# Delta rule: the RMS factor moved into the gate, both value heads projected in one accumulation, and the second chunk's projection placed in the next head's turn

## The diff under test

The RMS factor `rr` is multiplied in by `gate` (four operations of one batch each, where there was one for the group) and no longer by `add_x`. `project_out` accumulates both value heads of a chunk in PSUM; `add_x` is then a plain addition, twice per chunk. The transposes `turn` of chunk 1 and its projection move behind pieces of the next head. The order of several other parts on TensorE, ScalarE and VectorE is changed too: on TensorE, both groups of `from_state` with qT now stand ahead of `z3`.

```diff
--- before.py
+++ after.py
779.57 1.95 PE L548 MATMUL bank<-S,qT -381,7 +381,7 779.57 1.95 PE L548 MATMUL bank<-S,qT
             def load_wo(m, par, wait):
                 if wait:
 
-                    reach(sp, out_full, (m - 1) * NG)
+                    reach(sp, out_full, (m - 1) * NC)
                 sp.dma_start(wo[par][:], wout[:, bass.ds(m * HV, HV), :]).then_inc(wo_in[par], 16)
 
             def lanes(m, par):
779.57 1.95 PE L548 MATMUL bank<-S,qT -515,7 +515,7 779.57 1.95 PE L548 MATMUL bank<-S,qT
             def turn_t(n, g, level):
 
                 if level == FIRST_LEVEL + 1 and g == 0:
-                    reach(pe, out_free, n * NG)
+                    reach(pe, out_free, n * NC)
                 if level > FIRST_LEVEL + 1 or g >= 2:
                     pe.wait_ge(wt_ready, turned_w(n, g, level) - 2)
                 if level == LEVELS - 1:
779.57 1.95 PE L548 MATMUL bank<-S,qT -584,15 +584,17 779.57 1.95 PE L548 MATMUL bank<-S,qT
                     last = nc.tensor.transpose(ps[:, b, :], Y[g][:, b, :], ident)
                 last.then_inc(g_full[g], 1)
 
-            def project_out(n, j, par, c, h):
-
-                if c == 0 and h == 0:
+            def project_out(n, j, par, c):
+
+                if c == 0:
                     pe.wait_ge(wo_in[par], 16 * (j + 1))
-                reach(pe, out_free, n * NG + c * HV + h)
-                pe.wait_ge(yT_ready[c * HV + h], n + 1)
+                reach(pe, out_free, n * NC + c)
+                for h in range(HV):
+                    pe.wait_ge(yT_ready[c * HV + h], n + 1)
                 for b in range(B):
-                    last = nc.tensor.matmul(ob[b // 2][:, b % 2, :], YT[c * HV + h][:, b, :], wo[par][:, h, :],
-                                            start=True, stop=True)
+                    for h in range(HV):
+                        last = nc.tensor.matmul(ob[b // 2][:, b % 2, :], YT[c * HV + h][:, b, :], wo[par][:, h, :],
+                                                start=(h == 0), stop=(h == HV - 1))
                 last.then_inc(out_full, 1)
 
             for tile in range(2):
779.57 1.95 PE L548 MATMUL bank<-S,qT -620,12 +622,18 779.57 1.95 PE L548 MATMUL bank<-S,qT
             def body(n, j, par, stage, stage2):
                 m, mp = n + 1, 1 - par
                 mj = j + 1 if par else j
-                if not (isinstance(n, int) and n == 0):
-                    project_out(n - 1, j, 1 - par, 1, 1)
-                if stage:
-                    for tile in range(2):
-                        for hf in range(2):
-                            piece(m, mj, mp, tile, hf)
+                former = not (isinstance(n, int) and n == 0)
+                if stage:
+                    piece(m, mj, mp, 0, 0)
+                    piece(m, mj, mp, 0, 1)
+                if former:
+                    for g in range(HV, NG):
+                        turn(n - 1, g)
+                if stage:
+                    piece(m, mj, mp, 1, 0)
+                    piece(m, mj, mp, 1, 1)
+                if former:
+                    project_out(n - 1, j, 1 - par, 1)
                 for g in range(NG):
                     first_t(n, g)
                 gates_z(n, par, 0)
779.57 1.95 PE L548 MATMUL bank<-S,qT -676,30 +684,26 779.57 1.95 PE L548 MATMUL bank<-S,qT
                     products(m, mp, "QK", 1)
                 for g in range(HV, NG):
                     from_state(n, par, g, kT)
+                for g in range(HV, NG):
+                    from_state(n, par, g, qT)
                 gates_z(n, par, 3)
                 for g in range(HV, NG):
-                    from_state(n, par, g, qT)
+                    solve(n, par, g)
                 for g in range(HV):
                     turn(n, g)
-                for g in range(HV, NG):
-                    solve(n, par, g)
                 if stage:
                     v_tokens(m, 0, 0)
-                project_out(n, j, par, 0, 0)
+                    v_tokens(m, 0, 1)
                 for g in range(HV, NG):
                     outputs(n, g)
-                if stage:
-                    v_tokens(m, 0, 1)
-                project_out(n, j, par, 0, 1)
+                project_out(n, j, par, 0)
                 if stage:
                     v_tokens(m, 1, 0)
-                for g in range(HV, NG):
-                    turn(n, g)
-                if stage:
                     v_tokens(m, 1, 1)
-                project_out(n, j, par, 1, 0)
-                if not stage:
-                    project_out(n, j, par, 1, 1)
+                else:
+                    for g in range(HV, NG):
+                        turn(n, g)
+                    project_out(n, j, par, 1)
             each_head(pe, body)
 
         @block.scalar
779.57 1.95 PE L548 MATMUL bank<-S,qT -836,9 +840,14 779.57 1.95 PE L548 MATMUL bank<-S,qT
             def body(n, j, par, stage, stage2):
                 m, mp = n + 1, 1 - par
                 if stage:
-                    for tile in range(2):
-                        for hf in range(2):
-                            keep_raw(m, mp, tile, hf)
+                    keep_raw(m, mp, 0, 0)
+                    keep_raw(m, mp, 0, 1)
+                if not (isinstance(n, int) and n == 0):
+                    for g in range(HV, NG):
+                        keep_yT(n - 1, g)
+                if stage:
+                    keep_raw(m, mp, 1, 0)
+                    keep_raw(m, mp, 1, 1)
                 for g in range(NG):
                     keep_t(n, g)
                 if stage:
779.57 1.95 PE L548 MATMUL bank<-S,qT -873,22 +882,24 779.57 1.95 PE L548 MATMUL bank<-S,qT
                     act.wait_ge(at_ready[NG - 1], m)
                     keep(m, "QK", 0, QK)
                     keep(m, "QK", 1, QK)
-                    silu(m, mp, 2)
-                gate_z(n, 3)
                 for g in range(HV):
                     squares(n, par, g)
                 for g in range(HV):
-                    keep_yT(n, g)
+                    rms(n, g)
+                if stage:
+                    silu(m, mp, 2)
+                gate_z(n, 3)
                 if stage:
                     silu(m, mp, 3)
                 for g in range(HV):
-                    rms(n, g)
+                    keep_yT(n, g)
                 for g in range(HV, NG):
                     squares(n, par, g)
                 for g in range(HV, NG):
-                    keep_yT(n, g)
-                for g in range(HV, NG):
                     rms(n, g)
+                if not stage:
+                    for g in range(HV, NG):
+                        keep_yT(n, g)
             each_head(act, body)
 
         @block.vector
779.57 1.95 PE L548 MATMUL bank<-S,qT -985,7 +996,11 779.57 1.95 PE L548 MATMUL bank<-S,qT
             def gate(n, par, g):
                 dve.wait_ge(o_ready[g], n + 1)
                 kept(n + 1, ("z1", "z3")[g // HV])
-                nc.vector.tensor_tensor(Y[g][:], O[par][g][:], sz[:, g % HV, g // HV], ALU.mult).then_inc(y_ready[g], 1)
+                dve.wait_ge(rr_step[g], 3 * n + 3)
+                for b in range(B):
+                    last = nc.vector.scalar_tensor_tensor(Y[g][:, b, :], O[par][g][:, b, :], rr[g][:, b:b + 1],
+                                                          sz[:, g % HV, g // HV, b, :], ALU.mult, ALU.mult)
+                last.then_inc(y_ready[g], 1)
 
             def keep_state(n, g):
                 dve.wait_ge(g_full[g], n * G_STEPS[0] + S_STEP)
779.57 1.95 PE L548 MATMUL bank<-S,qT -1013,15 +1028,12 779.57 1.95 PE L548 MATMUL bank<-S,qT
                 dve.wait_ge(at_ready[g], n + 1)
                 nc.vector.tensor_tensor(E[par][g][:], v3(bank[g]), per_b(egk[par], 1, g % HV), ALU.mult).then_inc(qs_ready[g], 1)
 
-            def add_x(n, c, h):
-
-                g = c * HV + h
-                dve.wait_ge(rr_step[g], 3 * n + 3)
-                dve.wait_ge(out_full, n * NG + g + 1)
-                for b in range(B):
-                    rows = x_sb[:, b * NC + c, :]
-                    last = nc.vector.scalar_tensor_tensor(rows, ob[b // 2][:, b % 2, :], rr[g][:, b:b + 1], rows,
-                                                          ALU.mult, ALU.add)
+            def add_x(n, c):
+
+                dve.wait_ge(out_full, n * NC + c + 1)
+                for i in range(2):
+                    rows = x_sb[:].rearrange("p (b c) d -> p b c d", c=NC)[:, 2 * i:2 * i + 2, c, :]
+                    last = nc.vector.tensor_tensor(rows, ob[i][:], rows, ALU.add)
                 last.then_inc(out_free, 1)
 
             for r in raw:
779.57 1.95 PE L548 MATMUL bank<-S,qT -1041,10 +1053,10 779.57 1.95 PE L548 MATMUL bank<-S,qT
 
             def body(n, j, par, stage, stage2):
                 m, mp = n + 1, 1 - par
+                if stage:
+                    convolve(m, mp, 0)
                 if not (isinstance(n, int) and n == 0):
-                    add_x(n - 1, 1, 1)
-                if stage:
```

(26 more changed lines are left out.)

## The computation

```python
qkvz = (hidden_states @ W_qkvz).reshape(Bb, Ss, NUM_K, 2 * DK + 2 * RATIO * DV)
...
def step(state, inp):
    qt, kt, vt, gt, bt = inp
    state = state * jnp.exp(gt)[..., None, None]
    pred = jnp.einsum('bhk,bhkv->bhv', kt, state)
    delta = (vt - pred) * bt[..., None]
    state = state + kt[..., None] * delta[..., None, :]
    out = jnp.einsum('bhk,bhkv->bhv', qt, state)
    return (state, out)
...
core = core.transpose(1, 0, 2, 3)
var = jnp.mean(core * core, axis=-1, keepdims=True)
core = core * jax.lax.rsqrt(var + EPS) * norm_weight * jax.nn.silu(z)
return core.reshape(Bb, Ss, VAL_DIM) @ W_out
...
x = x + _L0_attn_ref(_layernorm(x, axis=-1), ...)
```

## The kernel as it stood

| | us |
|---|---|
| time, median of three | 3180.81 |
| the profiled execution's own time | 3174.76 |
| its span in the profile | 3173.0 |
| TensorE matmuls busy, whole span | 2613.6 (82%) |
| VectorE busy, whole span | 2291.9 (72%) |
| ScalarE busy, whole span | 1876.0 (59%) |
| 60 to 1430 us: TensorE, VectorE, ScalarE, GpSimd busy | 1239.57, 886.19, 693.62, 546.04 of 1370.00 |
| same stretch: granted TensorE clock | 0.96 |

### Profiler output for the unedited kernel

One profiled execution on the slowest core, in us unless ns is written; L12 is line 12 of the kernel. 1 busy time (PEld: TensorE's weight loads), 2 busy tenths in 40 slices (PEclk: granted clock), 3 DMA queues, 4 the chain that ended last, 5 costly groups with the idle time before them and its releaser, 6 DMA issues. The chain is left out here.

```text
span 3173.0 us, 60512 instructions
## 1 busy us (share of the span) xinstructions
PE 2613.6 (82%) x20142; PEld 1758.5 (55%) x20142; DVE 2291.9 (72%) x4469; ACT 1876.0 (59%) x4047; POOL 615.1 (19%) x937
## 2 busy tenths in 40 slices
PE   4999888899989888887773588878787878788877
PEld 3777777777877777776341344434343434344444
DVE  4566666666666666664557798889898979899856
ACT  3555544455545554442442488878787878788922
POOL 1443443333443444340221000000000000000000
PEclk9999999999999999998897799989998989999979
DMA  1000000000000000100331399999998999999910
GB/s 46 7 20 21 21 22 21 21 18 21 16 10 22 21 22 21 24 8 21 75 83 40 58 202 190 195 176 196 181 193 176 195 173 200 177 199 196 202 55 12
DMA packets 981118, 282.04 MB, mean 89 GB/s; under 512 B 934452, under 2 KB 974136, under 8 KB 980024
## 3 DMA queue, kind: packets, MB, share of 16 engines
q1 hardware_dynamic: 980792, 277.81, 44.2%
HBM read 43.76 MB, written 15.08 MB: 19 GB/s over the span
## 5 line engine op out<-in xcount | busy, mean ns | idle before, releaser
L1892 DVE TENSOR_REDUCE gmax<-a_ps 128x1 f32<-128x512 f32 (+1 forms) x1664 | 1011.7, 663 | 139.4 <-PE a_ps L1823 130.5
L1879 ACT ACTIVATE prob<-e_ps,bias,a_sq 128x1024 int16<-128x1024 f32 (+1 forms) x896 | 984.9, 1114 | 201.2 <-PE e_ps L1833 118.5
L1833 PE MATMUL e_ps<-K,Q 128*128 128x512 bf16 (+1 forms) x1664 | 517.5, 387 | 120.9 <-ACT prob L1879 78.9
L1823 PE MATMUL a_ps<-K,Q 128*128 128x512 bf16 (+1 forms) x1664 | 574.6, 386 | 13.7 <-DMA a_sq<-sq_all 13.5
L907 DVE SCALAR_TENSOR_TENSOR conv<-raw,cw,conv 128x1024 f32<-128x1024 f32 x192 | 319.0, 1662 | 69.0 <-ACT conv L735 64.5
L1845 PEld LDWEIGHTS o_ps<-V,pT 128*128 128x128 f16 (+1 forms) x6528 | 228.3, 97 | 193.0 <-issue 91.2
L1833 PEld LDWEIGHTS e_ps<-K,Q 128*128 128x128 bf16 x1664 | 127.6, 99 | 350.9 <-ACT prob L1879 285.2
L1845 PE MATMUL o_ps<-V,pT 128*128 128x16 bf16 (+1 forms) x6528 | 234.9, 170 | 84.5 <-DMA pT<-prob 70.6
L1823 PEld LDWEIGHTS a_ps<-K,Q 128*128 128x128 bf16 x1664 | 164.7, 99 | 207.2 <-DVE gmax L1892 50.6
L441 PE MATMUL pj<-xnT,wk 128*128 128x512 f32 x512 | 234.5, 601 | 10.9 <-DMA wk<-in_L_attn_W_qkvz 10.7
L734 ACT COPY raw<-pj 128x512 f32<-128x512 f32 x128 | 74.8, 585 | 223.9 <-PE pj L441 223.9
(11 more groups left out here) (239 smaller groups left out, 4450.4 us busy)
## 6 DMA issues: line engine op xcount, KB each, us to landing
wk<-in_L_attn_W_qkvz SPq DMA_DIRECT2D x16, 768.0 KB, 4.6
K<-k_parts SPq DMA_DIRECT2D x16, 600.4 KB, 6.5
k_parts<-k3T SPq DMA_DIRECT2D x25, 384.0 KB, 4.3
cx<-in_ctx SPq DMA_DIRECT2D x25, 256.0 KB, 3.7
pT<-prob SPq DMA_TRANSPOSE x384, 4.0
wo<-in_L_attn_W_out SPq DMA_DIRECT2D x16, 256.0 KB, 4.9
lane_n_dram<-NT SPq DMA_DIRECT2D x256, 8.0 KB, 2.0
V<-Vq SPq DMA_DIRECT2D x16, 204.0 KB, 6.9
```

The lines of the kernel that those rows point to most:

```text
L1823: nc.tensor.matmul(a_ps[(i % UNITS + k) % ARING][:, 0:ga(k).stop - ga(k).start], Q[hp][:, t * P:(t + 1) * P], K[hp][:, ga(k)], start=True, ...
L1833: last = nc.tensor.matmul(e_ps[(i + k) % 2][:, s - lo:e - lo], Q[hp][:, t * P:(t + 1) * P], K[hp][:, s:e], start=True, stop=True)
L1879: nc.scalar.activation(prob[parity(i)][:, ge(k)], e_ps[(i + k) % 2][:, 0:ge(k).stop - ge(k).start], ACT.Exp, bias=bias[parity(i)][:, 0:1], ...
L1892: nc.vector.tensor_reduce(gmax[parity(i)][:, k:k + 1], a_ps[(i % UNITS + k) % ARING][:, 0:ga(k).stop - ga(k).start], AX_X, ALU.max).then_i ...
```

## A guess before measuring

The prediction took the chain from z3 through transfers and inversion to bound each head, with the matrix engine's own way nearly as long. Its terms, 15 - 8 + 3 + 12 = +22 us, gave 3203 us, range 3180 to 3235.

## Timing with the edit

The edit cost 1.8% of the run time.

The changed kernel takes 3243.14 us (median of four, 3226.84 to 3245.07); the kernel before, timed beside it, 3182.72 us. The ratio, worked out from all executions of both and not from the medians alone, is 1.0178, 95% interval 1.0142 to 1.0214: 57 us slower, or 60 us by the medians. The forecast was 3203 us with a range of 3180 to 3235. The profiled execution took 3242.70 us, its span is 3240.7 us.

The account below looks back on a forecast made before the run.

Parts of the forecast that it names:

- a second chain (z3, transfers, inversion, W): Sync engine's wk load waits for z3; transfers and GpSimd inversion follow, so the next head may go on 31.3 us after z3.
- 0.3 to 1.3 us of slack: Before a head's first transposes: the margin by head between the chain from z3 and the matrix engine, about 0.9 us.
- the 8.2 us per head: Between heads on the matrix engine: waits for adds into x and slow projection matmuls taken out, 4.6 + 1.7 + 1.9 us.
- TensorE's only steady waits: Delta-rule part, between a head's last gate product and the next first transposes: 4.63 and 1.75 us for adds into x.
- the chain starts 2.0 us later: Each head: the groups of S with qT, 1.95 us, now run ahead of z3, delaying its chain some 2.0 us.
- the chain keeps its length of 31.3 us: From z3 to the next head's start: 31.3 us, however early the matrix engine comes.
- the shift costs 1.1 us per head, 15 us: Later z3 less the slack, +2.0 - 0.9 = +1.1 us per head, over 14 heads +15 us.
- Half speed behind waits, 12 us: Matrix engine after waits for gates and the copy: half speed adds 0 to 2 us per head, say +12.
- the gain of 8 us: Last transition between heads: no wk load there, so the gain from the removed waits stands, about -8 us.
- The last head, 3 us back: Last head's tail: squares, root, gate, transpose, copy and projection follow each other, giving about +3 us back.
- The rival that was named: Sync transfers and inversion shrink or start early, giving half of 8.2 us in 15 heads, 3120 us; chance of faster 0.12.

## Review

### Why the kernel became slower, and why the prediction fell short

The kernel became slower because the change put the gate product z3 behind the eight-matmul groups of S with qT. The sync engine's load of wk waits for z3, and behind that load, in program order, stand the transfers that feed the inversion on GpSimd and bring its result W back; the next head begins on TensorE with transposes of W. With z3 alone put back the kernel took 3187.57 us, 0.9995 of the kernel before it ran beside; with z3 left in its new place and only the sync engine's transfers for the inversion started about 2.7 us earlier it took 3178.64 us, 1.0006. The changed kernel stands at 1.0178 (1.0142 to 1.0214).

Point by point:

- That a second chain (z3, transfers, inversion, W) ends where TensorE's waits end, with 0.3 to 1.3 us of slack, so that the 8.2 us per head which the accounts seem to promise would not come: right. TensorE waited 43.7 us for W in the changed kernel. But the chain is not the only reason. With z3 put back, TensorE waits only 4.9 us for W, and a head still gains only 1.09 us, as other waits (1.83 us for the gate, 1.21 to 2.85 us for the copy of the transposed Y) stand where the waits for the additions stood.
- That TensorE's only steady waits lie between a head's last gate product and the next first transposes: not complete. A wait of 1.72 us for VectorE stands ahead of the matmuls of R with Kt in every head, before and after the change, and so takes no part in the loss.
- That the chain starts 2.0 us later: nearly right, 2.37 us. From the start of the matmuls of the state S with kT to the load of wk 3.71 us passed before (776.06 to 779.77) and 6.08 us after (802.63 to 808.71).
- That the chain keeps its length of 31.3 us, so that the shift costs 1.1 us per head, 15 us: this is the step that failed first. In every second head the chain's inversion ran into VectorE's convolution 0, which the change puts ahead of an addition: three steps took 3.8 us together instead of 0.7, and stretches of 89.7 and 94.6 us from head to head took turns. From the load of wk to the first transfer of W the chain took 28.4 us in such a head and 24.5 us in its neighbour, against 26.0 us in the head on which the forecast was built. With the convolution moved behind the addition the slow steps were gone and the heads averaged 90.53 us against 92.30 us. That leaves 1.7 us per head over the 88.84 us of before (24 us, where 15 had been set down), and 25 us for the collision, where nothing had been. Without that run's one outlying head of 96.89 us it would be 17 and 32 us.
- Half speed behind waits, 12 us: too small. In seven of fourteen heads the first transposes took 3.3 to 3.7 us instead of 1.9, about 11 us, and in six others the first projection took 5.2 to 5.4 us instead of 3.69, about 10 us. Both are part of the 48.4 us that the fourteen heads lost.
- That in the last transition, where no wk load stands in the queue, the gain of 8 us would stand: wrong, it was a loss of 6.4 us. From the matmuls with kT to the next first transposes 35.1 us pass, where 28.8 us did. The new tail has waits of its own. TensorE's timeline there:

```profile
1457.38 0.66 PE L584 MATMUL bank<-consts,AT 128*128 128x128 f32 x4 [1.83 <-DVE AT L1001]
...
1464.60 5.22 PE L596 MATMUL ob<-wo,T 128*128 128x256 f32 x16 [2.86 <-ACT T L801]
...
1474.19 0.84 PE L584 MATMUL bank<-consts,AT 128*128 128x128 f32 x4 [3.50 <-DVE AT L1001]
...
1477.23 5.73 PE L596 MATMUL ob<-wo,YT 128*128 128x256 f32 x16 [0.87 <-ACT YT L801]
```

  The waits of 1.83 us for the gate and 2.86 us for the copy stand in other heads too. Those of 3.50 and 0.87 us stand where TensorE has projection pieces to work on in the other heads, and both projections run in part at half speed (granted clock 0.70 and 0.64).
- The last head, 3 us back: 7.8 us, by the same sequence of gate, transposes, copy and projection, with waits of 3.18 and 0.87 us.

The sum: 24 (the later chain) + 25 (the collision) + 6 + 8 (the last two heads) + 2 (the first) = 65 us, against 64.8 us in the profile up to the next part. The first two are one measured loss of 48.4 us, split by the run with the convolution moved. The forecast had 15 + 12 - 8 + 3 = 22 us. The rival that was named, the chain shrinking so that TensorE's saved waits count, did not come about by itself, but it shows what the rest of the change is worth: with z3 put back a head takes 87.75 us, 1.09 us less than before, 15 us for fourteen; the first transposes of head 0 and the last two heads take 12 us of it back (0.9, 3.8 and 7.3 us), and the time is that of the kernel before.

How much the collision alone accounts for is not settled. The slow steps lengthen the inversion by 21 us in all, the run with the convolution moved gives 17 us by the ratios and 25 us by the heads (32 us without the outlier), and moving the convolution shifts other work as well. What is settled is that both it and the waits for W go when the transfers start in time. What makes long and short heads take turns was read from the traces and not tested: in the shorter head the projection at half speed (5.21 instead of 3.69 us) holds the next projection pieces and convolution 0 back until the inversion is over.

### What to carry to other kernels

Before moving an instruction on a busy engine, look who waits for it: here a small product had a load waiting for it that itself blocked an in-order queue of unrelated transfers, so its place in TensorE's order set the start of a 31 us chain. When two chains end within a microsecond of each other, as they did here, do not count the waits taken out of one as a gain until the other is shortened; the engines of the mended chain may also start work earlier, on top of something else: check GpSimd and VectorE for overlap in the new order. And a filled wait is paid again where there is no next iteration to fill it: count the last rounds of a loop by themselves.

### What the runs showed of the hardware

VectorE and GpSimd slowed each other in these runs while both worked on float32 data from SBUF, in either direction. GpSimd steps of 0.23 to 0.26 us took 1.21 to 1.31 us during a VectorE pass of 1.31 us; two VectorE multiplications of 1.44 us together took 3.34 us, and three convolution passes 5.39 instead of 3.92 us, while GpSimd ran operations on 128x512 elements. Letting the sync engine's transfers, and with them GpSimd's work, start earlier, with nothing else changed, made the kernel before 1.0103 (1.0079 to 1.0127) of its time.

After 2.85 us of idle time the sixteen matmuls of a head's first projection took 5.21 us in one head and 3.69 us in the next, with granted clocks of 0.70 (819.5 to 824.7 us) and 1.00 (909.2 to 912.9 us) in these stretches. The length of the wait just before it does not by itself decide whether TensorE goes on at 2.4 or at 1.2 GHz.
